# First attention's loop: where TensorE issues the maxima matmuls around the slot that turns the next head's queries

### What does this kernel compute?

```python
q = (x @ Wq + bq).reshape(1, B * N, H, hd)
kv = (cond @ Wkv + bkv).reshape(1, -1, 2, H, hd)
...
q = _fq_sym(q, axis=-1); k = _fq_sym(k, axis=-1); v = _fq_sym(v, axis=2)
attn = jnp.einsum('bhqd,bhkd->bhqk', q, k)
attn = jax.nn.softmax(attn.astype(jnp.float32), axis=-1)
attn = _fq_unsigned(attn, axis=-1)      # s = max / 255, round to integers
out = jnp.einsum('bhqk,bhkd->bhqd', attn, v)
```

### What was edited?

The turning slot issues its own piece as well, at its end, where before that piece waited for the next slot, which then had two. `ring` itself, the order of its entries and the number of entries are as before.

```diff
@@ -898,7 +898,7 @@
             turns = g == TURN and n + 1 < HEADS
             if turns:
                 ring.append(("turn", n + 1, 0))
-            until = max(issued, min(len(pieces), NM + AHEAD + s + 1 - turns))
+            until = max(issued, min(len(pieces), NM + AHEAD + s + 1))
             ring += pieces[issued:until]
             issued = until
             PLAN.append(range(start, len(ring)))
```

### What did one profiled run look like?

The page is one execution under the profiler, slowest core; times in us unless marked ns, Lnnn a source line. Parts: engine busy times, 40 slices in busy tenths (PEclk is TensorE's granted clock), DMA queues, the critical chain, the costliest instruction groups (busy, mean ns, idle before and its releaser), DMA issues. The chain is left out here.

```text
span 1045.6 us, 26522 instructions; the slowest of 8 cores (1038.6 to 1045.6 us)
## 1 busy us (share of the span) xinstructions
PE 930.0 (89%) x10800; PEld 475.5 (45%) x10800; DVE 859.8 (82%) x1065; ACT 753.7 (72%) x1363; POOL 644.4 (62%) x807
## 2 busy tenths in 40 slices
PE   5799999946589999999999999999999798788885
PEld 4688888824123333333333333433333356322332
DVE  5799999978999999999999999999971354576845
ACT  3488888855058888888888888888889342386843
POOL 5566666511058888888888888888889222214610
PEclk9899999956579999999999999999999899898999
DMA  5345555278403213333123331233000467200000
GB/s 108 104 136 159 140 156 151 71 138 105 127 1 50 41 18 41 49 50 48 18 34 49 49 50 25 27 49 50 2 2 2 122 119 151 73 2 1 2 1 10
DMA packets 41545, 66.16 MB, mean 63 GB/s; under 512 B 7032, under 2 KB 37284, under 8 KB 39868
## 3 DMA queue, kind: packets, MB, share of 16 engines
q1 hardware_dynamic: 41424, 64.47, 30.6%
HBM read 49.00 MB, written 15.46 MB: 62 GB/s over the span
## 5 line engine op out<-in xcount | busy, mean ns | idle before, releaser
L1084 ACT ACTIVATE v_front<-PS 126x512 f32<-126x512 f32 (+1 forms) x832 | 445.5, 588 | 100.6 <-PE PS L1007 61.9
L1102 DVE TENSOR_REDUCE mx_a<-PS 128x1 f32<-128x992 f32 x416 | 483.1, 1189 | 26.0 <-PE PS L990 20.9
L971 POOL TENSOR_SCALAR v_front<-v_front 126x1024 f16<-126x1024 f32 (+1 forms) x416 | 429.7, 1033 | 71.6 <-ACT v_front L1084 57.0
L1026 PE MATMUL PS<-v_front,ones_a 126*32 126x256 f32 x3264 | 266.5, 392 | 6.9 <-POOL v_front L971 5.1
L425 PE MATMUL PS<-wkv_parts,ctx_parts 128*128 128x256 f16 (+1 forms) x1224 | 161.7, 275 | 0.0
L425 PEld LDWEIGHTS PS<-wkv_parts,ctx_parts 128*128 128x128 f16 (+1 forms) x1224 | 118.6, 99 | 15.2 <-issue 0.3
L1026 PEld LDWEIGHTS PS<-v_front,ones_a 126*32 126x32 f32 x3264 | 65.8, 108 | 130.6 <-POOL v_front L971 96.7
L1029 PE MATMUL PS<-v_front,v 128*16 128x256 f16 x1632 | 122.8, 275 | 0.0
L497 POOL TENSOR_TENSOR v<-v 126x512 f16<-126x512 f32 x51 | 60.0, 1176 | 80.1 <-ACT v L632 80.1
L990 PE MATMUL PS<-v_front 51*128 51x496 f16 x520 | 100.0, 382 | 4.8 <-DVE mx_a L1102 3.9
L1007 PE MATMUL PS<-v_front 51*128 51x256 f16 x1020 | 100.8, 274 | 0.3
(11 more groups left out here) (335 smaller groups left out, 1097.9 us busy)
## 6 DMA issues: line engine op xcount, KB each, us to landing
v<-in_ctxT_dram SPq DMA_DIRECT2D x50, 252.0 KB, 3.6
d_k<-v SPq DMA_DIRECT2D x32, 378.0 KB, 5.1
v_front<-d_k SPq DMA_DIRECT2D x30, 200.8 KB
v_front<-d_k SPq DMA_DIRECT2D x30, 199.4 KB
K_a<-d_k SPq DMA_DIRECT2D x18, 200.8 KB
K_a<-d_k SPq DMA_DIRECT2D x18, 199.4 KB
v_back<-in_ctxT_own_dram SPq DMA_DIRECT2D x1, 1601.0 KB, 9.0
d_k<-k1p SPq DMA_DIRECT2D x2, 800.5 KB, 6.7
```

Source lines behind the costliest of these rows:

```text
L971: g.tensor_scalar(p[0:KT, k % RE, xs, :], e[0:KT, k % RE, xs, :], 1.0, SHIFT, ALU.mult, ALU.add).then_inc(rounded, 1)
L1026: pe.matmul(out(x, 2 * HD), ones[0:r, :], e[0:r, k % RE, x, :], start=(g == 0), stop=False, **where(x))
L1084: a.activation(e[0:KT, k % RE, 2 * h:2 * h + js, :].rearrange("p x t -> p (x t)"), self.PS[0:KT, (2 * k + h) % E_BANKS, 0:js * T], ACT.Exp ...
L1102: v.tensor_reduce(mx[:, n % 2, t, c:c + 1], banks[:, :, 0:CW], AX.XY, ALU.max).then_inc(ring_taken, 1)
```

### How fast was the old version?

| what | value |
|---|---|
| time, median of 3 | 1048.53 us (1047.88 to 1049.65) |
| profiled execution, its own time | 1047.4 us |
| its span on the slowest core (all cores) | 1045.6 us (1038.6 to 1045.6) |
| mean granted TensorE clock of the cores | 0.936 to 0.942; 1.00 in the stretch 549.87 to 614.40 us |
| busy in 549.87 to 582.14 us (32.27 us, one head) | PE 32.16, DVE 30.43, ACT 27.90, POOL 27.75 us |
| L1102 VectorE reduce, x416 | 1189 ns each |
| L1084 ScalarE exp, x832 | 588 ns each |
| score groups of two ordinary slots start at | 585.97 and 587.18 us, 1.21 us apart |

### What did the forecast say?

The prediction took a ring of waits between scores and exp, 1.21 us a slot, as the bound; 15 turns x 0.23 us = 3.4 us off 1048.5 gave 1045.1, forecast as 1045.2 us, 8 times in 10 between 1043.9 and 1048.2.

### Faster or slower?

About level: a run takes 0.22% less time than it did.

| | before | after |
|---|---|---|
| time, median, measured beside each other | 1049.15 us | 1046.82 us |
| ratio | | 0.9978 (95%: 0.9967 to 0.9988) |
| slowest core's span in the profile | 1045.6 us | 1044.1 us |
| busy over the span, PE / DVE / ACT / POOL | 930.0 / 859.8 / 753.7 / 644.4 us | 926.1 / 859.1 / 752.5 / 642.9 us |
| start of one turn to start of the next, a plain head | 32.13 us | 31.91 us |

The kernel is 0.22% faster, 2.3 us of 1048.5 (0.0022 x 1048.5; 1.3 to 3.5 us by the interval). Of 22 executions of each kernel, three before and two after lay over 1.5% above the fastest, and the ratio leaves them out. The last two rows are differences of the start times of L845, the instruction with which VectorE takes a turn; "plain" heads are those without the fold (a short extra group of matmuls that gathers the results of four heads) or another extra.

What follows compares the result with a forecast made beforehand.

Steps and rivals of the forecast that it cites:

- TensorE waits 0.35 us for p1's banks: Before the change, p3 needs p1's banks, free at 584.91, so TensorE stops 0.35 us and issues p3 at 584.97.
- VectorE starts p1 0.23 us earlier: After the turn: p1 takes the place at 583.08 instead of 583.31, VectorE starts it at 583.49, p3 goes 0.23 us earlier.
- A slot lasts 1.21 us because the scores wait for the exp before: In the loop: exp starts 0.49 us after its scores, lasts 0.59 us, and its end releases the next scores; 1.21 us a slot.
- Slot 24's scores may come 0.23 us later without delaying slot 25's: After the turn: slot 24's exp ends at 584.39; with 0.13 us of hand-over slot 25's scores go at 584.52, as today (584.51).
- 0.23 us per turn: Slot 26's scores move from 585.97 to about 585.74, saving 0.23 us per turn; later slots keep 1.21 us.
- 15 turns: The 15 turns in the loop's slots each save 0.23 us, giving 15 x 0.23 = 3.4 us.
- The rest of the kernel carries it to the end: Behind the loop's turns: the 3.4 us saved reach the kernel's end, 1048.5 - 3.4 = 1045.1 us.
- The other side: Rival: slot 24's delay passes through the exp ring, p3's wait stays; 0.2 us more per turn, 1051.5 us; slower given 0.06.

### Why was the prediction right, and where its reasoning and its sum were not?

**The main cause.** The kernel is faster because one wait per head on TensorE is shorter. A head takes 26 slots; in each, TensorE issues a group of score matmuls ("scores", L1007), a "piece" of two matmuls for the maxima (L990), and ones and value matmuls (L1026, L1029). Slot 23 of a head issues the turn; call p1, p2 and p3 the three pieces behind it. p3, issued in slot 25, waits for the PSUM banks of p1, as the ring has two pairs. The change issues p1 ahead of slot 24's scores instead of behind them, VectorE starts reducing it 0.23 us earlier, and the scores of slot 26 come 3.77 instead of 4.00 us behind the turn. With p1 alone moved they came at 3.78 us and the whole gain was there (31.91 us for a plain head, as with the change; 32.13 us before). With p2 alone moved there was none (32.13 us).

**"TensorE waits 0.35 us for p1's banks": right as to the wait, and 0.23 us of it counted.** With only p3 issued later, so that it does not meet the wait, and p1 as late as before, slot 26's scores also came at 3.77 us. The 0.35 us are the idle time in brackets of the weight load. What the wait cost is less: p3 came 0.46 us behind slot 25's scores, where a piece of a plain slot comes 0.23 us behind them (586.20 - 585.97 in the kernel before).

**"VectorE starts p1 0.23 us earlier": right.** Its idle time behind the turn fell from 1.03 to 0.80 us. That this equals the gain is no proof that VectorE bounds the head: with p1 right behind the turn the idle time was 0.15 us and the head took 32.03 us, 0.12 us more than with the change.

**"A slot lasts 1.21 us because the scores wait for the exp before": not borne out by the rows.** The prediction added 0.49 us from scores to the first exp (a ScalarE instruction, L1084), 0.59 us of exp and 0.13 us from its end to the next scores. In an ordinary slot of the kernel before:

```profile
585.97 0.39 PE L1007 MATMUL PS<-v_front,K_a 51*128 51x256 f16 x4
586.20 0.37 PE L990 MATMUL PS<-v_front 51*128 51x496 f16 x2
586.45 0.60 ACT L1084 ACTIVATE v_front<-PS 126x512 f32<-126x512 f32 x1 [0.38 <-PE PS L1007]
586.50 0.64 PE L1026 MATMUL PS<-v_front,ones_a 126*32 126x256 f32 x8
586.95 0.29 PE L1029 MATMUL PS<-v_front,v 128*16 128x256 f16 x4
587.18 0.39 PE L1007 MATMUL PS<-v_front,K_a 51*128 51x256 f16 x4
```

The exp ends at 587.05 and the next scores start at 587.18, 0.13 us later and 0.23 us behind the value matmuls (586.95). A piece, which waits for no exp, also starts 0.23 us behind the value matmuls (584.04 to 584.27 in the kernel after). So this 0.13 us is not a bare hand-over. Where the exp really was late, as in this slot of the kernel after, the scores started 0.05 us behind its end (457.10 to 457.15), and 0.43 us behind the value matmuls:

```profile
455.75 0.38 PE L1007 MATMUL PS<-v_front 51*128 51x256 f16 x4
...
456.50 0.60 ACT L1084 ACTIVATE v_front<-PS 126x512 f32<-126x512 f32 x1 [0.73 <-PE PS L1007]
456.72 0.29 PE L1029 MATMUL PS<-v_front,v 128*16 128x256 f16 x4
...
457.15 0.11 PEld L1007 LDWEIGHTS PS<-v_front 51*128 51x128 f16 x4 [0.53 <-ACT v_front L1084]
```

By these rows TensorE's own order of issue takes the 1.21 us of an ordinary slot (0.23 + 0.30 + 0.45 + 0.23 between the starts above), and the exp has some 0.07 us to spare (0.13 less 0.05 to 0.06). The prediction's sum came out in spite of this, since both paths gave 1.21 us; in that it was lucky. No kernel here changed ScalarE's work, so this is read from the rows and not tested.

**"Slot 24's scores may come 0.23 us later without delaying slot 25's": right.** They came at 1.32 us behind the turn instead of 1.11, and slot 25's at 2.52 us instead of 2.54. The prediction counted no slack behind that; the 0.07 us above were left. One head needed more, the one whose turn is the first after a fold. There ScalarE starts slot 24's exp 0.75 us behind the scores instead of 0.47 (0.77 in the kernel before); the traces don't say why. After the change most of that lateness reaches TensorE (the last rows above): the scores are 1.40 us apart (455.75 to 457.15) instead of 1.20, and this head gains 0.04 us (32.41 to 32.37) where the others gain 0.22.

**"0.23 us per turn": right to 0.01 us.** Slot 26's scores came 0.23 us earlier behind the turn, and a plain head gained 0.22 us. A little of the wait is left: p3's matmuls still start 0.26 us behind slot 25's scores (585.69 to 585.95) where 0.23 us is ordinary, and the next scores come after 1.25 us and not 1.21.

**"15 turns": the step that made the sum too large.** The loop has 15 turns, but the last has no pieces behind it: VectorE sits idle for 5.38 us before it, in both kernels, as all maxima are found by then. From that turn to the last score group it is 32.88 us in both kernels (median of 8 cores). So 14 heads can gain, one of them little: 13 x 0.22 + 0.04 = 2.9 us, and the traces show 451.94 - 449.06 = 2.88 us as the median of the cores. The prediction said 3.4 us.

**"The rest of the kernel carries it to the end": within what can be measured.** The measured ratio 0.9978 stands for 2.3 us with 1.3 to 3.5 us as its interval, and 2.9 us lies in it. The forecast of 1045.2 us lay 1.6 us below the measured 1046.82 us, inside its range of 1043.9 to 1048.2. Of the 3.4 us expected, 0.5 us are the sizes above (3.4 - 2.9); the 0.6 us between 2.9 and 2.3 is less than the uncertainty of the measurement.

**The other side did not come.** The rival had slot 24's delay passed on through the exps while p3's wait stayed, and each head 0.2 us longer. Only the one head above shows the first half of it, and nearly all of p3's wait did go.

TensorE was busy for 32.16 us of a stretch of 32.27 us before, and that did not show that a wait could be taken out: a plain head with the same matmuls now takes 0.22 us less. The Trainium skill, Perfetto Trace Analysis, "Identifying the Most-Contended Engine", says that the busy share of matmuls is not a good measure of how close TensorE is to its limit. By that rule, this case's trace agrees.

What stays open: how long a slot would be if ScalarE's exp or TensorE's own matmuls were made shorter, and why the exp starts late in the one head.

### What carries over to other kernels?

In this kernel, where two engines hand buffers through a ring of two, an item that was issued late cost nothing at its own place; its price fell due where the entry a ring's length later asked for the same buffer. Look there for a wait in brackets, and take as the size of the gain by how much the spacing of the starts exceeds that of an ordinary place (0.23 us here, where the brackets said 0.35), less what the moved item costs its neighbours. The idle time of the consumer can shrink much further without bringing anything (0.80 to 0.15 us of idle time here, and a head 0.12 us longer). When two paths give the same length for a step, look for a place where one of them is late before calling it the one that sets the pace. Count the occurrences from the order of the ring, not from the loop's index: the last turn had nothing behind it.

### What did the runs show of the hardware?

An isolated stall of TensorE appears in some cores of some runs. In the profile after, one core lost 1.47 us in one head (33.38 instead of 31.91 us); no other core and no core of the profile before shows a stall of that size in these heads. Its rows put it down to issue, in the middle of an ordinary group of value matmuls:

```profile
374.69 0.12 PEld L1026 LDWEIGHTS PS<-v_front,ones_a 126*32 126x32 f32 x4 [1.37 <-issue]
374.70 0.42 PE L1026 MATMUL PS<-v_front,ones_a 126*32 126x256 f32 x4 [1.07 <-issue]
```

One core of the kernel with p1 alone moved and one of that with p2 alone moved lost 1.4 and 1.2 us in one head as well. Such a stall is half the size of the whole effect in the loop (2.9 us). The time that the cores need from the turn ahead of the loop to the first in it spreads by nearly as much (36.5 to 37.6 us before, 36.6 to 37.9 us after), which is why heads were compared here and not spans.
